# One-hot marks of a pair by one comparison each, all on VectorE, and the score sums of the loop on GpSimd, in a graph kernel

## The edit

- The numbers to compare with (`iota_pair`) become bf16. The tables `loA` and `pairA` become `lo_twice` and `pair_twice`: bf16, each value stored twice side by side, in the same memory. Filling them takes two copies where one was.
- `mark` makes `ohl` of a pair in one `tensor_tensor` comparison (4 x 126 columns) and `ohp` in another (4 x 250), for k = 0 and k = 1 alike. `places` on ScalarE is gone, and with it the wait of `count` for it. `ohl` has memory of its own.
- In slots with one pair VectorE does `keys` and `values` before `take0` and `take1`.
- `add_scores` of the loop's 200 chunks goes to GpSimd, between the second gather and the second subtraction of a slot, one chunk behind; `part_alpha` has two halves. The 24 steps after the loop keep it on VectorE.
- The branch of `puts` for the residual counts (not taken here) is dropped on ScalarE; SyncE has one branch per slot for both.

```diff
         def mark(m, k):
             dve.wait_ge(s_counted, m + 1)
-            for t in range(2):
-                for j in range(JA):
-                    if k == 0:
-                        dve.tensor_scalar(ohl[:, k, t, j, :], iota_p[0:P, :], loA[:, bass.ds(2 * m + t, 1), j], None, ALU.is_equal)
-                    oh_pair = dve.tensor_scalar(ohp[:, k, t, j, :], iota_pair[0:P, :], pairA[:, bass.ds(2 * m + t, 1), j], None, ALU.is_equal)
-            oh_pair.then_inc(s_marked, 1)
+            dve.tensor_tensor(ohl[:, k, :, :].rearrange("p g (c d) -> p g c d", d=2), twice(iota_pair[:, 0:PL], PL), numbers(lo_twice, m, PL), ALU.is_equal)
+            dve.tensor_tensor(ohp[:, k, :, :].rearrange("p g (c d) -> p g c d", d=2), twice(iota_pair[:, :], PW), numbers(pair_twice, m, PW),
+                              ALU.is_equal).then_inc(s_marked, 1)
...
+            def twice(row, n):
+                return row[0:P, :].rearrange("p (c d) -> p c d", d=2).unsqueeze(1).to_broadcast([P, 2 * JA, n // 2, 2])
+
+            def numbers(of, m, n):
+                return of[:, bass.ds(2 * m, 2), :, :].rearrange("p t j d -> p (t j) d").unsqueeze(2).to_broadcast([P, 2 * JA, n // 2, 2])
...
-        iota_pair = sb("iota_pair", [128, PW], F16)
+        iota_pair = sb("iota_pair", [128, PW], BF16)
...
-            for tab, q, js in ((pairA, QA, JA), (loA, QA, JA), (dstB, QB, G)):
+            for tabs, q, js in (((pair_twice[:, :, :, 0], pair_twice[:, :, :, 1]), QA, JA), ((lo_twice[:, :, :, 0], lo_twice[:, :, :, 1]), QA, JA), ((dstB,), QB, G)):
...
+                    for tab in tabs:
+                        turned_tab = dve.tensor_copy(...)
...
 @block.gpsimd
+            def add_scores(q, s):
+                c = pool.value_load(walkB[0:1, 0, bass.ds(s, 1)], min_val=0, max_val=NC - 1)
+                pool.wait_ge(s_reduced, s + 1)
+                if not isinstance(s, int) or s >= 1:
+                    pool.wait_ge(s_alpha, s)
+                o = alpha_em[:, bass.ds(c * (G * H), G * H)]
+                pool.tensor_tensor(o, o, part_alpha[:, q, :], ALU.add).then_inc(s_alpha, 1)
...
                 gather_x(q, g + 4, (1,))
+                if not isinstance(g, int) or g >= 1:
+                    add_scores(1 - q, g - 1)
                 rest1(q, g + 4)
                 gather_x(q, g + 4, (2, 3))
...
 @block.scalar
-            def places(m, k, seen):
-                act.wait_ge(s_counted, m + 1)
...
-                for m, k, seen in ahead:
-                    if k == 1:
-                        places(m, k, seen)
...
 @block.tensor
-                if k == 1:
-                    pe.wait_ge(s_placed, seen + 1)
...
 @block.vector
-            def scores(s, c, keys_made=None, of=bank[0]):
+            def scores(s, half, c, keys_made=None, of=bank[0]):
...
+                if not isinstance(s, int) or s >= 2:
+                    dve.wait_ge(s_alpha, s - 1)
+                dve.reduce_sum(part_alpha[:, half, :], qk[:, :, :].rearrange("p j (h k) -> p (j h) k", h=H), axis=AX_X).then_inc(s_reduced, 1)
...
+                if len(pairs) == 1:
+                    dve.wait_ge(s_radc, done(g))
+                    keys(q, g, 0)
+                    keys(q, g, 1)
+                    values(i, q)
+                    c = chunk_of(g)
                     take0(m, k)
+                    scores(g, q, c)
+                    take1(m, k)
```

More of the change, by code:

```diff
@@ L59, in gnn @@
     PW = NB * WA
+    PL = P + P % 2
     GW = 500 // WA
@@ L404, in put_rest, with puts @@
                 sp.dma_start(adj_res[:, bass.ds(w, 1), :].rearrange("p o c -> p (o c)"), cnt_res_rows[:, k, t, :]).then_inc(s_adj_res_st[k], 16)
[L406 to L409, removed]
-                for t in range(2):
-                    put(w[t], k, t)
-                with sp.If(over_sp["reg"]):
[L413 to L416, removed]
+            def puts(pairs):
+                for m, k, seen in pairs:
+                    if k == 0:
+                        sp.wait_ge(s_narrowed, m + 3)
+                        sp.sem_inc(s_pad, 1)
+                        w = windows_of(m)
+                        for t in range(2):
+                            put(w[t], k, t)
+                with sp.If(over_sp["reg"]):
+                    for m, k, seen in pairs:
+                        w = windows_of(m)
+                        sp.wait_ge(s_dropped, m + 1)
+                        sp.sem_inc(s_pad, 1)
+                        for t in range(2):
+                            put_rest(w[t], k, t)
                 sp.sem_inc(s_pad, 1)
@@ L471, in slot @@
                 next_loads(i, q, g)
-                for m, k, seen in pairs:
-                    if k == 0:
-                        puts(m, k)
+                if pairs:
+                    puts(pairs)
                 next_row(i, q, g)
@@ L509, in _ @@
             with sp.If(over_sp["reg"]):
+                for m, k, seen in one_pair(IT - 1, 1):
+                    w = windows_of(m)
+                    sp.wait_ge(s_dropped, m + 1)
+                    sp.sem_inc(s_pad, 1)
+                    for t in range(2):
+                        put_rest(w[t], k, t)
                 for k in range(2):
@@ L620, in _ @@
                 slot(q, q - 2)
-            with pool.Fori(0, IT - 2) as i:
+            for q in range(2):
+                slot(q, q)
+            with pool.Fori(1, IT - 2) as i:
                 for q in range(2):
@@ L624, in _ @@
             part3(1, NC - 1)
+            for s in range(NC - 5, NC):
+                add_scores(s % 2, s)
             pool.sem_inc(s_weighted, NV)
@@ L723, in puts @@
                     put(w[t], k, t)
[L724 to L729, removed]
             def narrow(m, k, seen):
@@ L734, in narrow, with slot @@
                 act.copy(cnt_bf[:, k, :, :], cnt[:, k, :, :]).then_inc(s_narrowed, 1)
-            def places(m, k, seen):
-                act.wait_ge(s_counted, m + 1)
-                for t in range(2):
-                    for j in range(JA):
[L740 to L746, removed]
+            def slot(i, q, pairs):
                 g = 2 * i + q
@@ L982, in edges, with count @@
                 mm.then_inc(s_edges, 1)
-            def count(m, k, seen):
+            def count(m, k):
                 pe.wait_ge(s_marked, m + 1)
-                if k == 1:
-                    pe.wait_ge(s_placed, seen + 1)
                 pe.wait_ge(s_taken, m + 2)
@@ L1014, in slot @@
                 m, k, seen = pairs[0]
-                count(m, k, seen)
+                count(m, k)
                 if within(g + 2):
@@ L1423, in slot @@
                 m, k, seen = pairs[0]
-                take0(m, k)
-                dve.wait_ge(s_radc, done(g))
-                keys(q, g, 0)
-                take1(m, k)
-                keys(q, g, 1)
-                values(i, q)
-                c = chunk_of(g)
-                for m, k, seen in pairs[1:]:
+                if len(pairs) == 1:
[4 more added lines that the diff above has]
+                    c = chunk_of(g)
                     take0(m, k)
-                scores(g, c)
-                for m, k, seen in pairs[1:]:
+                    scores(g, q, c)
                     take1(m, k)
-                add_scores(g, c)
+                else:
+                    take0(m, k)
+                    dve.wait_ge(s_radc, done(g))
+                    keys(q, g, 0)
+                    take1(m, k)
+                    keys(q, g, 1)
+                    values(i, q)
+                    c = chunk_of(g)
+                    m, k, seen = pairs[1]
+                    take0(m, k)
+                    scores(g, q, c)
+                    take1(m, k)
             gated(0, 0)
```

60 lines of the change are left out of this document (23 added, 37 removed).

## The program it belongs to

```python
# layer 0, over the edges
k = (x[src] * (sh @ Wang_k.T) @ Wlin_k) * (relu(ea @ W1k + b1k) @ W2k)
v = (x[src] * (sh @ Wang_v.T) @ Wlin_v) * (relu(ea @ W1v + b1v) @ W2v)
alpha = einsum('ehq,qk,ehk->eh', q[dst], Wdot, k)
attn = softmax of alpha over the edges of each dst
out = segment_sum(attn * v, dst) @ Wout
# layer 1, three times
agg = segment_sum(x[src], dst)
h = x + agg
```

## Baseline

| what | value |
|---|---|
| median of 3 runs | 2600.02 us (2594.71 to 2604.07) |
| profiled execution, its own time | 2603.01 us |
| its span in the trace | 2601.2 us |
| slots with two pairs, start to start | 7.84 us each on average |
| slots with one pair, start to start | 7.78 us each on average, 7.38 in undisturbed ones |

### Profiler output for the unedited kernel

One profiled execution on the slowest core, in us unless ns is written; L12 is line 12 of the kernel. 1 busy time (PEld: TensorE's weight loads), 2 busy tenths in 40 slices (PEclk: granted clock), 3 DMA queues, 4 the chain that ended last, 5 costly groups with the idle time before them and its releaser, 6 DMA issues.

```text
span 2601.2 us, 73299 instructions
## 1 busy us (share of the span) xinstructions
PE 2094.8 (81%) x15819; PEld 1683.0 (65%) x15819; DVE 1911.8 (73%) x5706; ACT 1352.2 (52%) x3011; POOL 1448.7 (56%) x1459
## 2 busy tenths in 40 slices
PE   3158888888888888888888888865599987989895
PEld 2147777777777777777777777755477774444443
DVE  4669999999999999999998777757777774020204
ACT  1048888888888888888887666631200002010101
POOL 4347777777777777777777777720388880000000
PEclk9569999999999999999999999985699998999897
DMA  3445555555555555555555444443377763434331
GB/s 71 48 98 130 133 133 130 130 131 134 132 134 133 132 132 133 134 130 131 136 129 132 116 114 113 117 132 55 111 224 225 224 187 143 161 149 161 140 158 38
DMA packets 392944, 344.16 MB, mean 132 GB/s; under 512 B 284525, under 2 KB 322353, under 8 KB 390192
## 3 DMA queue, kind: packets, MB, share of 16 engines
q1 hardware_dynamic: 250303, 234.58, 32.7%
q0 software_dynamic: 69056, 54.09, 9.0%
q10 hardware_dynamic: 73520, 54.66, 7.3%
HBM read 236.91 MB, written 105.21 MB: 132 GB/s over the span
## 4 chain that ended last, share of the span: by engine, by line
DVE 32%; PE 29%; issue 20%; DVEq 13%; POOL 2%; DMA 1%; ACT 1%; SPq 1%; ACTq 0%; POOLq 0%
PE bank L1113 12%; PE bank L991 7%; DVE bufR L1376 6%; DVE bufR L1388 4%; DVE bufR L1375 4%; DVEq L1557 3%; DVE qk L1358 3%; PE bank L979 2%; DVEq L1376 2%; DVE bufP L1554 2%; PE bank L981 2%; DVE bufA L1338 1%; DVEq L1375 1%; DVE bufR L1383 1%; POOL bufA L583 1%
## 5 line engine op out<-in xcount | busy, mean ns | idle before, releaser
L593 POOL DMA_INDIRECT xg<-in_x_dram,idx_slot x800 | 978.5, 1223 | 419.7 <-PE bank L961 268.0
L979 PE MATMUL bank<-W2c,bufA 128*125 128x192 f32 x1600 | 411.2, 340 | 25.5 <-DVE bufP L1343 24.1
L1376 DVE TENSOR_SCALAR bufR<-iota_pair,mark_mem 125x250 bf16<-125x250 f16 x1424 | 387.8, 315 | 0.0
L991 PE MATMUL bank<-bufR 125*125 125x250 bf16 x1424 | 229.5, 283 | 193.5 <-DVE bufR L1376 106.4
L981 PE MATMUL bank<-Wlv,bufA 128*125 128x128 f32 x1600 | 359.3, 307 | 0.0
L991 PEld LDWEIGHTS bank<-bufR 125*125 125x125 bf16 x1424 | 147.7, 136 | 248.9 <-issue 143.3
L979 PEld LDWEIGHTS bank<-W2c,bufA 128*125 128x125 f32 x1600 | 260.0, 196 | 70.5 <-issue 48.7
L980 PEld LDWEIGHTS bank<-Wlk,bufA 128*125 128x125 f32 x1600 | 292.8, 195 | 0.0
L1079 PE MATMUL bank<-bufA 125*125 125x136 f32 x1792 | 260.4, 290 | 22.1 <-DVE bufP L1554 16.8
L980 PE MATMUL bank<-Wlk,bufA 128*125 128x64 f32 x1600 | 270.6, 252 | 0.0
L636 POOL TENSOR_TENSOR bufA<-bufR,alpha_em 125x544 f32<-125x544 f32 x224 | 247.5, 1111 | 31.5 <-PE bank L1079 21.0
(11 more groups left out here) (232 smaller groups left out, 3945.5 us busy)
## 6 DMA issues: line engine op xcount, KB each, us to landing
v_table<-bufP SPq DMA_DIRECT2D x200, 272.0 KB
bufR<-v_table SPq DMA_DIRECT2D x116, 272.0 KB, 3.0
bufR<-v_table ACTq DMA_DIRECT2D x108, 272.0 KB, 3.0
alpha_em<-adj SPq DMA_DIRECT2D x9, 3125.0 KB, 9.8
bufA<-adj SPq DMA_DIRECT2D x9, 3125.0 KB, 9.9
bufR<-local_dst SPq DMA_DIRECT2D x204, 125.0 KB
adj<-bufR SPq DMA_DIRECT2D x358, 62.5 KB
adj<-bufR ACTq DMA_DIRECT2D x356, 62.5 KB
```

Of the source, the lines that this page charges most:

```text
L593: pool.indirect_dma_start(xg[:, q * G + j, :], None, x, bass.IndirectOffsetOnAxis(ap=idx_slot[:, q, j:j + 1], axis=0)).then_inc(s_x_rows[q ...
L979: pe.matmul(pair_bank(j // 2)[:, j % 2, 0:DK + D], lhsT=hidT[:, q, e], rhs=W2c[:, :], start=True, stop=True)
L991: mm = pe.matmul(bank[4][0:P, t * PW:(t + 1) * PW], lhsT=ohl[:, k, t, j, :], rhs=ohp[:, k, t, j, :], start=(j == 0), stop=(j == JA - 1))
L1376: oh_pair = dve.tensor_scalar(ohp[:, k, t, j, :], iota_pair[0:P, :], pairA[:, bass.ds(2 * m + t, 1), j], None, ALU.is_equal)
```

## Expected

VectorE was taken to set the pace of slots with two pairs, nearly half of the span. 72 us there plus 13 in slots with one pair made 85, from 2603 to 2518, less 3 for the median: 2515 us, range 2465 to 2595.

## Timing with the edit

Change in run time: -4.2%.

The changed kernel takes **2492.60 us** (median of 4 runs, 2483.85 to 2496.86) against 2602.05 for the kernel before (4 runs): ratio 0.958, 95% interval [0.955, 0.961], 109 us faster. 2515 was forecast, in a range from 2465 to 2595. The profiled execution took 2483.85 us, the fastest of the four; its span is 2482.1.

A forecast was written before the change was run, and what follows sets the result against it.

The forecast's parts named there:

- The sign and the marks: Whole kernel: faster, chance 0.80; VectorE's two mark instructions 0.33 and 0.59 us apart, a pair 0.92 us.
- the upper bound: VectorE's marks: the most a pair could cost, 1.57 + 0.14 = 1.71 us, against a lower end of 0.50.
- rival (a): VectorE's marks: doubled layout doesn't bring two results a tick, a pair costs 1.71 us; about 2762 us, slower; chance 0.13.
- What the marks save: VectorE, slots with two pairs: marks go from 2.52 to 2.16 us, saving 0.36 us a slot.
- the stall of 0.23: VectorE's marks: extra 0.23 us a slot while a GpSimd gather was under way, kept in the forecast.
- The sum on VectorE: VectorE, slots with two pairs: losing `add_scores` saves 0.10 us a slot.
- Both paces stay under 7.38: Slots with two pairs: TensorE at about 7.1 and GpSimd at 7.08 us stay below VectorE's slot of 7.38.
- the 7.08 of the forecast: GpSimd's pace per slot: 6.77 us plus 0.31 for the sum, its register load covered by the gather.
- rival (b): GpSimd becomes the bound: load uncovered and operations held up by marks, 7.67 us a slot; about 2586 us; chance 0.15.
- the 72 us of this stage: Slots with two pairs: the forecast saving, 156 x (7.84 - 7.38) = 72 us.
- Slots with one pair: Takes moved behind `values` shorten TensorE's chain; slots go from 7.38 to GpSimd's 7.08 us: 44 x 0.30 = 13 us saved.
- Rival (c): VectorE's marks held up by GpSimd's operations, about 0.3 us more stall, slot 7.68; 2562 us; chance 0.12.

The follow-up runs named there:

- e4: Changed kernel with each mark's number read again at an innermost step of 0 instead of from a pair of copies: 2724.48 us, ratio 1.049 to the kernel before.
- e2: Kernel before with only the loop's score sums moved to GpSimd (`part_alpha` doubled): 2539.41 us, ratio 0.977 to the kernel before.
- e1: Changed kernel with the loop's score sums back on VectorE: 2485.41 us, ratio 0.956 to the kernel before.
- e6: Changed kernel with one more 128-column reduction on VectorE in every slot with two pairs: 2496.15 us, ratio 0.959 to the kernel before.
- e7: Changed kernel with sums on GpSimd only in slots with two pairs, on VectorE in slots with one: 2477.89 us, ratio 0.952 to the kernel before.
- e3: Changed kernel with the takes again in front of keys and values in slots with one pair: 2487.82 us, ratio 0.958 to the kernel before.
- e11: e7 with the takes again in front of keys and values in slots with one pair: 2484.53 us, ratio 0.956 to the kernel before.
- e5: Changed kernel with one more 125x32 add on GpSimd in every slot of the loop: 2552.10 us, ratio 0.983 to the kernel before.
- e8: Changed kernel with GpSimd's sum ahead of the slot's second gather: 2482.84 us, ratio 0.954 to the kernel before.
- e12: The marks alone once more, the same kernel as e10: 2466.28 us, ratio 0.949 to the kernel before.
- e10: e1 with the takes in front again in slots with one pair, so the marks alone: 2463.11 us, ratio 0.946 to the kernel before.

## Review

### Why the prediction was right, and where it was not

**The sign and the marks.** Right, with its price: 0.33 and 0.59 us apart, 0.41 and 0.67 long, a pair 0.92. e4 gives the upper bound nearly to the digit (0.59 + 1.11 = 1.70 for a pair, against 1.71 in rival (a)) and shows that rival (a) was a matter of layout, with bf16 in both. The Trainium skill ("VectorE: DVE Perf Modes", section "The perf-mode tier table") gives a bf16 `tensor_tensor` in SBUF twice the rate of an f32 one; the trace agrees where the numbers stand twice, at 0.52 ns a result, and e4's go at half that rate, 1.04.

**What the marks save.** Mis-sized: 0.36 us a slot forecast, 2.66 - 2.02 = 0.64 measured to the first take. On the mean of all slots with two pairs it went from 2.66 to 2.00. The step that was wrong is the stall of 0.23, kept within the marks: in the slot shown they have none. Without it the forecast would have been 2.52 - 1.93 = 0.59, against 0.61 measured to the end of the marks; the rest is the gap before the take, 0.14 before and 0.11 now. Part of the stall went to the one-hot (0.09 on the mean).

**The sum on VectorE.** Mis-sized: 0.10 forecast, 7.85 - 7.65 = 0.20 in e2. The row read was a slot in which the next product followed at once; over the 150 slots from 200 to 1380 us of the trace of before it followed by 0.23 on the mean, 0.55 in one of four. The new wait of `reduce_sum` does not show among the waits, as said.

**The bound.** Here a step failed. "Both paces stay under 7.38" took VectorE for the bound; it was GpSimd, near the 7.08 of the forecast (7.14 measured), because VectorE had come below it. That 7.08 came so near is luck in part: the sum moved the next instruction by 0.21, not 0.31, and the gather beside the marks took 1.40, not 1.22. This is the mechanism of rival (b) without its price: the register load stayed covered (the sum starts 0.02 us behind the gather), and the slot came to 7.21 rather than 7.67. VectorE's slot, by an estimate from the measured terms, comes to 7.84 - 0.64 - 0.20 + 0.09 = 7.09, the 0.09 for the one-hot, where 7.38 was forecast; so the 72 us of this stage became 99. The two engines need nearly the same, and so e1 and e6, which load VectorE, come to 7.25 and 7.30.

**Slots with one pair.** 13 us forecast and 15 measured, but not for the reason given, so the number is luck. The slots were to come from 7.38 to 7.08; they came from a mean of 7.78 to 7.43. I had read two slots at full clock and taken them for all, and so missed that falls of the clock cost 0.40 a slot before and nothing now. And the pace of 7.08 was missed, because the sum runs into the marks (0.76 for 0.26); e7, without it, comes to 7.12. The moved takes, named as the cause of the gain, brought none (e3, e11). The moved sum alone, with the takes in front and the old marks, brings these slots to 7.01 (e2): so the takes were not what held them at 7.38.

**Rival (c)** was right as a mechanism in the slots with one pair, and e5, e8 and e12 show it too; with two pairs the gather beside the marks (1.40) and the one-hot (0.57) do. The Trainium skill ("SBUF — State Buffer", section "SBUF: two separate sides") has the later of two such operations blocked until the other ends; the sum that ended 0.10 us behind the mark fits that. VectorE was not the bound there, so the price fell on GpSimd.

**What stood against the sum** was that its parts were added. Sums alone were worth 59 us, marks alone 134 to 139, both with the takes 109. Beside cheap marks the sum won nothing in slots with two pairs (7.21 in the changed kernel, in e10 and in e12). In slots with one pair it left VectorE, 222.98 / 286.98 = 78% busy in e10, for GpSimd, which sets the pace there.

### What to carry to other kernels

When a change relieves one engine in two ways and loads another, price each part with the other one already made: the second may move the bound and lose. An instruction that shares its time with a neighbour on GpSimd or VectorE has two prices, 0.26 and 0.76 us here, and which one holds depends on what it lies beside; look for its place, not only its length. Take a stage's pace from all its slots, with the clock beside them, not from two that look undisturbed.

### What was not expected of the hardware

A comparison of two bf16 tensors with rows of two elements inside and a step of 0 around them takes 667 ns for 1000 results, and 1189 ns with the step of 0 inside. A falling clock cost 2.9 us in one slot of the kernel before (10.32 against 7.38): the granted clock went to its lower level after gaps in TensorE's work (0.32, 0.62 and 0.30 busy in the microseconds from 1440, 1442 and 1443), and came back after a stretch without one. The same program took 6.83 us a slot in one profile and 7.25, then 6.9, in another: GpSimd's subtraction and VectorE's long mark lay apart in the first, and side by side in the second until they parted.
